# Attention outputs turned by VectorE and moved by transfers, in a graph attention layer followed by a graph convolution (float32, one core)

**Profile.** The page is one execution under the profiler, slowest core; times in us unless marked ns, Lnnn a source line. Parts: engine busy times, 40 slices in busy tenths (PEclk is TensorE's granted clock), DMA queues, the critical chain, the costliest instruction groups (busy, mean ns, idle before and its releaser), DMA issues.

```text
span 2944.6 us, 58953 instructions
## 1 busy us (share of the span) xinstructions
PE 2879.7 (98%) x16400; PEld 2500.3 (85%) x16400; DVE 2547.6 (87%) x5489; ACT 2226.7 (76%) x4116; POOL 1914.6 (65%) x1131
## 2 busy tenths in 40 slices
PE   6899999999999999999999999999999999999997
PEld 5788888888888888888888888888888888888885
DVE  6888888888888888888888888888888888888884
ACT  5878777877777877777777777777777777777873
POOL 2667666667666676666676666676666666566763
PEclk9999999999999999999999999999999999999998
DMA  5656555665655665656666556656566656566562
GB/s 154 167 141 164 148 149 146 157 158 146 163 143 149 159 162 142 159 144 150 153 163 150 149 146 155 157 146 163 143 152 153 163 142 155 147 155 153 146 152 68
DMA packets 374716, 442.68 MB, mean 150 GB/s; under 512 B 44176, under 2 KB 306320, under 8 KB 374672
## 3 DMA queue, kind: packets, MB, share of 16 engines
q1 hardware_dynamic: 374672, 442.15, 60.0%
HBM read 72.88 MB, written 33.55 MB: 36 GB/s over the span
## 4 chain that ended last, share of the span: by engine, by line
PE 91%; DVE 3%; DMA 2%; SPq 2%; issue 1%; ACT 1%; POOL 1%; DVEq 0%; POOLq 0%; ACTq 0%
PE group_bank L424 56%; PE score_bank L480 15%; PE o_bank L504 15%; PE o_bank L514 2%; PE group_bank L468 2%; DMA KS<-KS 1%; SPq L369 1%; DVE blocks L775 1%; DVE score_bank L765 0%; SPq L360 0%; POOL PTLO L1003 0%; DVE KS L742 0%; DVE stats L818 0%; DVE hT L750 0%; ACT hn L630 0%
## 5 line engine op out<-in xcount | busy, mean ns | idle before, releaser
L1003 POOL TENSOR_TENSOR PTLO<-PTLO,PTHI 128x1024 fp32r<-128x1024 f32 x512 | 1232.1, 2406 | 736.6 <-ACT PTHI L612 736.1
L605 ACT ACTIVATE score_bank<-score_bank,nmin 128x512 f32<-128x512 f32 x1024 | 678.4, 663 | 413.7 <-DVE nmin L765 401.9
L765 DVE CUSTOM_DVE_ANT_0 score_bank<-score_bank,mask 128x512 f32<-128x512 f32 x1024 | 711.3, 695 | 243.5 <-PE score_bank L480 230.9
L775 DVE STREAM_TRANSPOSE blocks<-score_bank 128x512 f32<-128x512 f32 x1024 | 728.3, 711 | 62.4 <-ACT score_bank L605 58.3
L480 PE MATMUL score_bank<-KS,QS 128*128 128x512 f32 x2048 | 654.7, 401 | 24.6 <-DVE blocks L775 10.2
L504 PE MATMUL o_bank<-PTHI,VS 128*128 128x256 f32 x2048 | 540.0, 286 | 8.3 <-POOL PTLO L1003 8.2
L612 ACT CAST PTHI<-PTLO 128x1024 fp32r<-128x1024 f32 x512 | 537.3, 1049 | 14.1 <-DMA PTLO<-blocks 7.1
L504 PE MATMUL o_bank<-PTLO,VS 128*128 128x256 f32 x2048 | 531.3, 281 | 0.0
L504 PEld LDWEIGHTS o_bank<-PTHI,VS 128*128 128x128 f32 x2048 | 387.7, 189 | 43.4 <-POOL PTLO L1003 5.9
L504 PEld LDWEIGHTS o_bank<-PTLO,VS 128*128 128x128 f32 x2048 | 386.6, 189 | 31.7
L424 PE MATMUL group_bank<-AT,H 128*128 128x512 f32 x1524 | 400.2, 398 | 9.7 <-DVE H L941 9.4
(11 more groups left out here) (78 smaller groups left out, 3438.5 us busy)
## 6 DMA issues: line engine op xcount, KB each, us to landing
PTLO<-blocks SPq DMA_DIRECT2D x2048, 128.0 KB, 2.7
KS<-KS SPq DMA_DIRECT2D x256, 256.0 KB, 4.1
hn<-in_x_dram SPq DMA_DIRECT2D x128, 256.0 KB, 3.8
acc<-in_x_dram SPq DMA_DIRECT2D x128, 256.0 KB, 2.9
out_dram<-res SPq DMA_DIRECT2D x128, 256.0 KB, 2.6
blocks<-in_L_gnn_Wk_dram SPq DMA_DIRECT2D x1, 1024.0 KB, 8.2
res<-in_L_gnn_Wq_dram SPq DMA_DIRECT2D x1, 1024.0 KB, 10.4
acc<-in_adj_dram SPq DMA_DIRECT2D x1, 1024.0 KB, 12.6
```

The source lines that it names most:

```text
L605: nc.scalar.activation(scores[:], scores[:], ACT.Exp, scale=-1.0, bias=nmin[:, h, i:i + 1], accum_out=sums[:, h, i:i + 1]).then_inc(exp_do ...
L765: nc.vector.tensor_tensor_reduce(scores[:], scores[:], mask[:, i], 1.0, 3.4e38, ALU.add, ALU.min, nmin[:, h, i:i + 1]).then_inc(masked, 1)
L775: nc.vector.transpose(to[:, :, :, i % 2], score_bank[score_place(m)][:].rearrange("p (j c b) -> p b j c", j=TB, b=4)).then_inc(turned, 1)
L1003: nc.gpsimd.tensor_tensor(PTLO[:, k % 4], PTLO[:, k % 4].bitcast(F32), PTHI[:, k % 2].rearrange("p m q r -> p q m r").bitcast(F32), ALU.su ...
```

**Starting point.**

| what | value |
|---|---|
| time before, median of 3 runs | 2946.5 us (2946.32 to 2948.31) |
| the profiled execution: time, span | 2946.38 us, 2944.6 us |
| busy over the span | PE 98%, DVE 87%, ACT 76%, POOL 65%, DMA engines 60% |
| 200 to 1500 us: busy of 1300 | PE 1298.78, DVE 1148.75, ACT 1001.68, POOL 860.82, granted TensorE clock 1.00, DMA share 0.61 |
| one batch in the middle of the run | 89.3 us (V groups start at 1411.65 and again at 1500.99 us) |
| chain that ended last | PE 91%, of it the transposes of `turn_out` (L514) 2% |
| end of the last batch | last weigh matmul ends at 2904.60 us, last addition to `acc` at 2908.83 us |
| VectorE's 32x32-block turn of a 128x512 bank (L775) | 711 ns |

**Computes.**

```python
x: (32, 512, 512) float32;  adj: (512, 512), 0 or 1
h = relu(layernorm(x))
q, k, v = (h @ W + b for W, b in ((Wq, bq), (Wk, bk), (Wv, bv)))     # 8 heads of 64
weights = softmax(q @ k.T / sqrt(64) + where(adj == 0, -1e9, 0))     # per head, over the nodes
x = x + weights @ v
h = relu(layernorm(x))
x = x + norm_adj @ (h @ weight) + bias                               # norm_adj: adj scaled by the degrees
```

**Change tried.**

- A head's bank is no longer summed first. VectorE turns the whole bank in 32x32 blocks into `stage` (`turn_out`), four transfers carry the partition groups of `stage` to `landed` (`exchange_out`), and GpSimd adds low to high, multiplies by the inverted sums (`make_attention`) and adds to `acc` (`add_attention`), head by head. Four step tables give the places. TensorE's transposes, ScalarE's copy and VectorE's addition, division and direct addition are gone; the bank is free for a new head when VectorE has turned it.
- Negated mean and variance plus epsilon of the layer norms are made by GpSimd, not VectorE.
- In `ORDER`, K3 and Q3 stand ahead of V2 and V3, X0 and X1 ahead of G0, and K0 of the next batch ahead of G3; the tables of the second layer norm are moved by a step or so, and `INSTEAD`, `K_DOUBLE` and `AFTER_HAD` follow the order.

```diff
 ORDER = (
-    ("L", 0, -2), ("L", 1, -2), ("K", 2, 0), ("L", 2, -2), ("Q", 2, 0), ("L", 3, -2), ("V", 2, 0), ("V", 3, 0),
-    ("K", 3, 0), ("Q", 3, 0), ("G", 0, -1), ("X", 0, 1), ("G", 1, -1), ("X", 1, 1), ("G", 2, -1), ("X", 2, 1),
-    ("X", 3, 1), ("G", 3, -1), ("K", 0, 1), ("Q", 0, 1), ("V", 0, 1), ("V", 1, 1), ("K", 1, 1), ("Q", 1, 1),
+    ("L", 0, -2), ("L", 1, -2), ("K", 2, 0), ("L", 2, -2), ("Q", 2, 0), ("L", 3, -2), ("K", 3, 0), ("Q", 3, 0),
+    ("V", 2, 0), ("V", 3, 0), ("X", 0, 1), ("X", 1, 1), ("G", 0, -1), ("X", 2, 1), ("G", 1, -1), ("X", 3, 1),
+    ("G", 2, -1), ("K", 0, 1), ("G", 3, -1), ("Q", 0, 1), ("V", 0, 1), ("V", 1, 1), ("K", 1, 1), ("Q", 1, 1),
 )
...
-X1_STATS = (5, 5, 6, 6)
-X1_RSTD = 7
-X1_APPLY = (8, 8, 10, 11)
-X1_HI = (9, 9, 11, 12)
-X1_LO = (10, 10, 12, 14)
+X1_STATS = (6, 6, 7, 7)
+X1_RSTD = 8
+X1_APPLY = (9, 9, 10, 11)
+X1_HI = (10, 10, 11, 12)
+X1_LO = (11, 12, 12, 14)
...
-ADD_BV = (15, 18, 20, 22)
+ADD_BV = (18, 20, 22, 26)
...
-K_DOUBLE = {6: (2, 0), 15: (3, 0), 25: (0, 1), 31: (1, 1)}
+K_DOUBLE = {6: (2, 0), 13: (3, 0), 24: (0, 1), 31: (1, 1)}
...
+TURN_AT = (7, 11, 15, 21, 24, 28, 31, 35)
+MOVE_AT = (8, 12, 19, 22, 26, 28, 31, 35)
+MAKE_AT = (15, 16, 22, 24, 28, 30, 34, 37)
+ADD_AT = (18, 19, 23, 25, 29, 31, 34, 37)
...
-        osum = sb("osum", [P, 2, TB, P])
+        stage = sb("stage", [P, 4, TB, 32])
+        landed = sb("landed", [P, 2, 4, TB, 32])
...
+            def exchange_out(b, h):
+
+                sp.wait_ge(o_turned, HEADS * b + h + 1)
+                sp.sem_inc(sp_gate, 1)
+                need(sp, att_added, HEADS * b + h - 1)
+                for q in range(4):
+                    sp.dma_start(landed[:, h % 2, q].rearrange("p i r -> p (i r)"),
+                                 stage[32 * q:32 * q + 32].rearrange("c b i r -> c b (i r)")).then_inc(o_landed, 16)
...
-                    if h % 2 == 0:
-                        need(pe, o_done, HEADS * b + h - 1)
-                    else:
-                        pair_left(pe, b, h // 2 - 1)
+                    need(pe, o_turned, HEADS * b + h - 1)
...
-            def turn_out(b, p):
-
-                pe.wait_ge(o_done, HEADS * b + 2 * p + 2)
-                for i in range(TB):
-                    mm = nc.tensor.transpose(o_bank[1][:, P * i:P * i + P], osum[:, p % 2, i], ident[:])
-                mm.then_inc(o_turned, 1)
...
-                nc.scalar.copy(osum[rows, h // 2 % 2].rearrange("p i n -> p (i n)"), o_bank[h % 2][HD:P, :]).then_inc(o_lower, 1)
...
-                nc.vector.tensor_tensor(both, o_bank[h % 2][0:HD, :], both, ALU.add).then_inc(o_done, 1)
+            def turn_out(b, h):
+
+                dve.wait_ge(pv_done, HALVES * b + 2 * (h + 1))
+                nc.vector.sem_inc(dve_gate, 1)
+                need(dve, o_landed, 64 * (HEADS * b + h))
+                nc.vector.transpose(stage[:], o_bank[h % 2][:].rearrange("p (i c b) -> p b i c", i=TB, b=4)).then_inc(o_turned, 1)
...
             def rstd(n, b):
+                pool.wait_ge(moments_done[n], TB * (b + 1))
+                nc.gpsimd.sem_inc(pool_gate, 1)
+                nc.gpsimd.tensor_scalar(ln[n]["mv"][:, :, 0], ln[n]["mv"][:, :, 0], -1.0, None, ALU.mult).then_inc(nmean_done[n], 1)
+                nc.gpsimd.tensor_scalar(ln[n]["var"][:], ln[n]["mv"][:, :, 1], EPS, None, ALU.add).then_inc(var_done[n], 1)
...
+            def make_attention(b, h):
+
+                pool.wait_ge(o_landed, 64 * (HEADS * b + h + 1))
+                mine = landed[:, h % 2, 0:2]
+                nc.gpsimd.tensor_tensor(mine, mine, landed[:, h % 2, 2:4], ALU.add).then_inc(o_summed, 1)
+                pool.wait_ge(rsums_done, PAIRS * b + h // 2 + 1)
+                pool.wait_ge(o_summed, HEADS * b + h + 1)
+                nc.gpsimd.tensor_tensor(mine, mine, sums[:, h].unsqueeze(1).unsqueeze(3).to_broadcast([P, 2, TB, 32]),
+                                        ALU.mult).then_inc(att_made, 1)
+
+            def add_attention(b, h):
+                pool.wait_ge(att_made, HEADS * b + h + 1)
+                pool.wait_ge(acc_biased, PAIRS * b + h // 2 + 1)
+                to = acc[:, :, HD * h:HD * h + HD].rearrange("p i (q r) -> p q i r", q=2)
+                nc.gpsimd.tensor_tensor(to, to, landed[:, h % 2, 0:2], ALU.add).then_inc(att_added, 1)
...
-                    if part_of:
+                    early = n == MAKE_AT[HEADS - 1] % GB
+                    if part_of and not early:
                         pt_lo_part(*part_of)
...
+                    for done_head in heads_at(MAKE_AT, b, n, first):
+                        make_attention(*done_head)
+                    for done_head in heads_at(ADD_AT, b, n, first):
+                        add_attention(*done_head)
+                    if part_of and early:
+                        pt_lo_part(*part_of)
```

More of the change, by code:

```diff
@@ L42 @@
 ORDER = (
[3 rows of a table removed]
[3 rows of a table added]
 )
 PARTS = (3, 2, 3, 3, 2, 3, 2, 3) * 4
-X1_STATS = (5, 5, 6, 6)
-X1_RSTD = 7
-X1_APPLY = (8, 8, 10, 11)
-X1_HI = (9, 9, 11, 12)
-X1_LO = (10, 10, 12, 14)
-X_STATS = (26, 27, 28, 29)
+X1_STATS = (6, 6, 7, 7)
[3 more added lines that the diff above has]
+X1_LO = (11, 12, 12, 14)
+X_STATS = (26, 27, 29, 30)
 X_RSTD = 30
@@ L63 @@
 ADD_BIAS = (6, 6, 8, 10)
-ADD_BV = (15, 18, 20, 22)
-ACC_LOAD = (11, 11, 13, 14)
-K_DOUBLE = {6: (2, 0), 15: (3, 0), 25: (0, 1), 31: (1, 1)}
+ADD_BV = (18, 20, 22, 26)
+ACC_LOAD = (12, 13, 13, 15)
+K_DOUBLE = {6: (2, 0), 13: (3, 0), 24: (0, 1), 31: (1, 1)}
 STORE = {2: 0, 4: 1, 7: 2, 9: 3}
-LAST_STORE = {25: 0, 27: 1, 29: 2, 31: 3}
-INSTEAD = {("K", 0, 1): ("L", 0, -1), ("Q", 0, 1): ("L", 1, -1), ("V", 0, 1): ("L", 2, -1), ("V", 1, 1): ("L", 3, -1)}
+LAST_STORE = {26: 0, 28: 1, 30: 2, 31: 3}
+INSTEAD = {("Q", 0, 1): ("L", 0, -1), ("V", 0, 1): ("L", 1, -1), ("V", 1, 1): ("L", 2, -1), ("K", 1, 1): ("L", 3, -1)}
 BEFORE = tuple(zip([("X", c, 0) for c in range(CB)] + [("K", 0, 0), ("Q", 0, 0), ("V", 0, 0), ("V", 1, 0)],
@@ L76 @@
 AFTER = tuple(zip([("G", i, -1) for i in range(CB)] + [("L", n, -1) for n in range(TB)], (1, 2, 0, 3, 4, 1, 2, 0)))
-AFTER_HAD = ((0, ("L", 3, -2)), (1, ("L", 1, -2)), (2, ("L", 2, -2)))
+AFTER_HAD = ((0, ("L", 2, -2)), (1, ("L", 3, -2)), (2, ("L", 1, -2)))
 def parts(group):
@@ L160, in head_after, with heads_at @@
     return since // TB if since % TB == 0 else None
[L163 to L185, removed]
+TURN_AT = (7, 11, 15, 21, 24, 28, 31, 35)
+MOVE_AT = (8, 12, 19, 22, 26, 28, 31, 35)
+MAKE_AT = (15, 16, 22, 24, 28, 30, 34, 37)
+ADD_AT = (18, 19, 23, 25, 29, 31, 34, 37)
+def heads_at(table, b, n, first):
+    return [(b - m // GB, h) for h, m in enumerate(table) if m % GB == n and not (first and m >= GB)]
 def ours(b, k, per, first):
@@ L281, in gnn_layers @@
         done = {k: sem(f"{k}_done") for k in "XAKQVGL"}
-        dve_gate = sem("dve_gate")
+        dve_gate, pool_gate = sem("dve_gate"), sem("pool_gate")
         stats_done = [sem(f"stats_done{n}") for n in range(2)]
@@ L298, in gnn_layers @@
         exchanged = [sem(f"exchanged{s}") for s in range(4)]
-        o_lower, o_done = sem("o_lower"), sem("o_done")
-        o_turned, rsums_done, att_done, att_added, pair_added = (
-            sem(n) for n in ("o_turned", "rsums_done", "att_done", "att_added", "pair_added"))
+        o_turned, o_landed, o_summed, rsums_done, att_made, att_added = (
+            sem(n) for n in ("o_turned", "o_landed", "o_summed", "rsums_done", "att_made", "att_added"))
         acc_biased, res_ready = sem("acc_biased"), sem("res_ready")
@@ L310, in need @@
                 eng.wait_ge(s, count)
[L312 to L316, removed]
-            else:
-                need(eng, att_done, DIVIDED * b + divided(p) + 1)
         def nth(group, b):
@@ L380, in batch @@
                         exchange(b, n // 2 + 1)
+                    for done_head in heads_at(MOVE_AT, b, n, first):
+                        exchange_out(*done_head)
                     for t in range(TB):
@@ L412, in _ @@
             batch(BATCH - 1, last=True)
+            exchange_out(BATCH - 1, HEADS - 1)
             for n in range(TB):
@@ L528, in batch @@
                             weigh(b, TB * h + q)
-                        done_pair = ours(b, pair_after(TB * h + q, 1), PAIRS, first)
-                        if done_pair:
-                            turn_out(*done_pair)
             pe.wait_ge(ident_ready, 1)
@@ L558, in _ @@
                 weigh(BATCH - 1, n)
-            turn_out(BATCH - 1, PAIRS - 1)
             for part in after:
@@ L642, in batch @@
                         n = TB * h + q
-                        done_head = ours(b, head_after(n, 0), HEADS, first)
-                        if done_head:
-                            o_lower_half(*done_head)
                         part_of = ours(b, rounded(n), HALVES, first)
@@ L703, in _ @@
             for n in range(HEADS * TB, TB * (HEADS - 1) + WEIGH_LAG + 1):
-                done_head = head_after(n, 0)
```

(35 more changed lines are left out.)

**After the run.** The kernel now needs 4.6% more time.

The changed kernel took 3082.8 us (median of 4 runs, 3069.5 to 3089.0) against 2946.7 us: a ratio of 1.0455, with a 95% interval of 1.042 to 1.0489. It is 136 us slower, where 48 us less were forecast.

What follows compares the result with a forecast made beforehand. TensorE was taken to bound the kernel, busy 1298.78 of 1300 us mid-run. From 2946.5 us, minus 56 for transposes, plus 4 for late subtractions or exchanges, plus 4 at the end: 2898.5; predicted 2898 us, range 2884 to 2925.

Steps and rivals of the forecast that it cites:

- What TensorE gains: TensorE's stream: removing 128 groups of four transposes, 0.44 us each, saves 56 us in all.
- GpSimd: GpSimd: three passes a head, 0.74 us each, 17.8 us a batch less 3.9; about 73 us busy of 87.5.
- The end: End of the run: turn, issue, landing and three passes take 8.1 us in place of 4.2, plus 4 us.
- The allowance of 4 us for late subtractions or exchanges over the whole run: Whole run: late subtractions or exchanges were allowed to add 4 us.
- The new order costs TensorE nothing: TensorE's stream: the new order of groups was taken to add 0 us.
- The rival I had named: Late head output ahead of a GpSimd subtraction, fuller queues: TensorE waits over 2.3 us a batch, about 2960 us; slower overall 0.09.

**Why the prediction was wrong.**

**Main cause.** The change adds 32 issues of 0.60 us to each batch on SyncE's in-order queue, 20 us in a batch of 93 us, and they delay the block exchanges and the doublings of K behind them, on which ScalarE, VectorE and TensorE wait. With only one of the four transfers of a head issued, all else in place (three quarters of each output are left out), the kernel took 2903 us in place of 3083: 180 us. With all four issued but a quarter of the bytes it took 3077 us. With the same transfers added to the old kernel, read by nobody, 2946 us became 3066. The traces show the delay itself: on average over batches 5 to 28 an exchange started 0.11 us after its blocks were turned in the old kernel, 1.27 us in the changed one and 0.41 us with one transfer of four. Once started it took nearly the same time to its last landing, 4.8, 4.9 and 4.8 us. SyncE also waited 81 us for outputs not yet turned, which holds up what stands behind them, but it waited 95 us with one transfer of four.

**What TensorE gains: right.** The prediction took 0.44 us for each of 128 groups of transposes, 56 us in all. With one issue of four the kernel ended 44 us under the old one, so most of the 56 us came through, in spite of the new order and GpSimd's passes; there TensorE was busy for 98% of the span again.

**GpSimd: right.** It was put at 0.74 us a pass and 13.9 us more a batch. The three passes took 0.74, 0.61 and 0.74 us, and GpSimd's busy time grew by (2333.1 - 1914.6) / 32 = 13.1 us a batch. It was the engine I watched, and it was not the limit: 81% busy, with the kernel at 2903 us.

**The end: right as far as it went.** 8.1 us were forecast from the last weigh matmul to the last addition; the trace shows 3035.39 to 3042.73 us, 7.3 us, against 4.2. Not forecast: just before it TensorE waited 4.6 us for the last subtraction (2.6 us before the change), which stood in GpSimd's stream behind a head's output, for whose landing GpSimd had waited 1.4 us.

**The allowance of 4 us for late subtractions or exchanges over the whole run: the step that failed.** The prediction had the row: 2.50 us for four issues. It used it as the delay of one output, and never summed it on SyncE's stream, which no busy table lists, since issuing isn't counted as busy. In one batch of the old kernel there are 64 issues of exchanges and 20 others; at 0.60 and 0.3 to 0.6 us that makes about 47 us of 89, and 32 more make 67 of 93 us. Over 200 to 2800 us the issues filled 53% of the time before and 72% after. On average there is room for that. But the queue is in order, so one group of four makes an exchange wait up to 2.5 us, and two such things in a row spend the slack. SyncE had 1000 us of waits for VectorE, which looks ample, and 377 were left; from 200 to 1500 us TensorE's busy time fell by 51 us: 1298.78 of 1300 us before, 1248.07 after. ScalarE's waits for landed exchanges rose from 7 to 413 us. DMA engines at 66% on average gave no sign of it, though in 9 us around one of the late exchanges their share was 0.95. Where 4 us were allowed, three of the four transfers of a head alone cost 180 us.

The Trainium skill, Perfetto Trace Analysis, section "What 'DMA-bound' means", lists the DMA sequencer as a limit of its own, seen when the issuing engine's track is solid with DMA slices. The trace agrees in part: SPq is 27% of the chain, yet the track was not solid over a batch, about 67 of 93 us. The same place says that large descriptors are what matters for that limit. Here as many descriptors of a quarter of the size changed nothing (3077 against 3083 us), and a quarter of the transfers, so also of their descriptors, brought 2903 us. Whether the same bytes in fewer and larger descriptors would have cost less, no run here shows.

**"The new order costs TensorE nothing": wrong as well.** In the old kernel the order alone cost 47 us (2994 us), 33.5 of them in TensorE's wait for VectorE to empty the bank of V3, which G0 now wants after two short transposes. It is no fixed price: with the new order and one output transfer of four the kernel fell only 12 us short of the 56 us. In the changed kernel the order is worth 97 us: 3083 us with it, 2986 us with the old tables. Of these, 59 us came back when the two transfers that double K of pair 3 were put back from step 13 to step 15 (3024 us); the exchange behind them then started 2.9 us after its blocks were turned in place of 4.2. With idle transfers in the old kernel the order cost only 18 us more, so how it adds up with a crowded queue depends on the neighbours, and that part is not settled.

**The rival I had named** (GpSimd's head work and late outputs hold up subtractions) had the right side and named the fuller queue. It put over 2.3 us a batch at about 2960 us; 32 times 2.3 us on the forecast of 2898 are 2972 us. Measured against the forecast, the kernel lost (3083 - 2898) / 32 = 5.8 us a batch. GpSimd's added work is not the cause: it was all there in the kernel of 2903 us. Late outputs are not needed for it: in the old kernel, idle transfers that no compute engine waits for cost 120 us by themselves. They did occur in the changed kernel, where GpSimd waited 221 us for landed outputs (66 us with one transfer of four) and TensorE's waits for subtractions rose from 8.2 to 25.6 us. How much of that comes from late outputs and how much from late exchanges isn't shown.

**Another queue was no cure.** With the outputs' transfers issued by ScalarE, SyncE's waits for VectorE were 1095 us, as easy as before the change, and the kernel took 3088 us: ScalarE's instructions waited 506 us for issues, 302 of them ahead of the cast that the weighing needs. The Trainium skill, DMA: Bandwidth & Descriptors, section "Issuing engines are not separate DMA queues", says that starting transfers from several engines saves only the sequencer's time to initiate them, usually small beside the transfer. In this case that time is not small: on SyncE four issues take 2.5 us and the last lands 2.1 us after its own issue; and what it saved on SyncE it cost on ScalarE. The transfers were also slower: issued by ScalarE, an output landed a median 3.0 us after its issue.

**What to carry to other kernels.**

Sum the issues of the engine that starts the transfers as you would sum any engine: count times length for each batch, and then look at what stands behind each new group in program order; an average of 72% still cost 180 us here. When work moves from the limiting engine to transfers, count the transfers: here the change was 4.5% slower with all of them, and 1.5% faster than the old kernel with a quarter of them, though that kernel leaves out three quarters of each output. When groups are reordered, check for each bank how much work stands between the group that fills it and the next that wants it.

**What the runs showed of the hardware.**

The issue of a transfer of 32 partitions by 4 blocks took a median of 603 ns on SyncE's queue at 64 KB and at 16 KB alike, and 605 ns at 128 KB; the load or store of a block of rows of 256 KB took only 0.34 to 0.38 us. So in these cases the issue's length went by the form of the transfer and not by its size. One place was different: the four issues of an exchange took 2.5 us as a rule, but 3.4 us on average right behind the loads of `acc` and the doubling of K in step 13, where the DMA share was 0.95 in the stretch shown. From ScalarE's stream four issues took 2.5 to 3.8 us, median 2.9, and ScalarE's compute instructions behind them waited that long.
